# Reordered steps of five engine programs between a mixture-of-experts layer and the next attention

### What is the reference?

```python
x = _layernorm(x + _L0_attn_ref(x, ...))            # A0: 32 heads of 16, causal
x = _layernorm(x + _L0_xattn_ref(x, ctx, ctx))      # AC: autocorrelation by FFT, top 9 lags ("mixture")
x = _layernorm(x + _L0_ffn_ref(x, ...))             # MOE: below
x = _layernorm(x + _L1_attn_ref(x, ...))            # A1: q/k layernorm, ALiBi
x = _layernorm(x + _L1_xattn_ref(x, ctx, ...))      # XA
x = _layernorm(x + _L1_ffn_ref(x, ...))             # FF

def _L0_ffn_ref(x, base_W, gate_W, lora_A, lora_B):  # 28 experts, top 2, rank 8
    base = xf @ base_W.T
    logits = xf @ gate_W.T
    top_vals, top_idx = jax.lax.top_k(logits, TOP_K)
    top_probs = jax.nn.softmax(top_vals / TEMP, axis=-1)
    gate_full = jnp.zeros((N, N_EXPERTS)).at[jnp.arange(N)[:, None], top_idx].add(top_probs)
    h = jnp.einsum('nd,erd->ner', xf, lora_A)
    h = h * (gate_full * SCALING)[:, :, None]
    return base + jnp.einsum('ner,eor->no', h, lora_B)
```

### Which lines change?

Nothing is added or removed; six places in the orders of four engines change. TensorE sums the last mixture before it transposes trip 1's gated values. ScalarE norms trip 0's tiles ahead of trip 1's exponentials, and does its A1 step `FIRST + 6` ahead of `gated_split(3)`. GpSimd splits all pieces of the q, k and v weights, 11 to 13, before `rstd` of trip 0, where it split only piece 11 before. VectorE adds the last mixture before the low half of trip 1's gated values.

```diff
@@ -1198,8 +1198,8 @@
             each(experts_out, 0)
             each(gates_and_rank, 1)
             each(base, 1)
+            shifted_sum(B - 1)
             each(gated_to_rank, 1)
-            shifted_sum(B - 1)
             each(x_to_features, 2, MOE, 0)
             each(experts_out, 1)
             pe.wait_ge(w_split, FREE + PIECES_QKV1)
@@ -1601,8 +1601,8 @@
             each(gated_split, 0)
             each(xT_split, 1, MOE, 0)
             norm_mixture(B - 3)
+            close_layer(0)
             each(gate_exp, 1)
-            close_layer(0)
             each(gated_split, 1)
             each(xT_split, 2, MOE, 0)
             norm_mixture(B - 2)
@@ -1618,9 +1618,9 @@
                 attention_step(1, i)
             close_layer(2)
             each(gate_exp, 3)
-            attention_step(1, FIRST + 5)
+            for i in range(FIRST + 5, FIRST + 7):
+                attention_step(1, i)
             each(gated_split, 3)
-            attention_step(1, FIRST + 6)
             close_layer(3)
             for i in range(START + 1, DRAIN + 1):
                 attention_step(1, i)
@@ -1918,10 +1918,9 @@
             rstd_mixture(B - 3)
             shift_products(B - 1)
             rstd_mixture(B - 2)
-            piece(B + 3)
+            for p in range(B + 3, 2 + 3 * KT):
+                piece(p)
             each(rstd, MOE, 0)
-            for p in range(B + 4, 2 + 3 * KT):
-                piece(p)
             rstd_mixture(B - 1)
             for p in range(2 + 3 * KT, 4 + 3 * KT):
                 piece(p)
@@ -2349,8 +2348,8 @@
             close_layer(0)
             each(top_gates, 1)
             each(gated, 1)
+            add_mixture(B - 1)
             each(gated_split, 1)
-            add_mixture(B - 1)
             each(xT_split, 2, MOE, 0)
             attention_step(1, FIRST)
             close_layer(1)
```

### What did one profiled run look like?

The page is one execution under the profiler, slowest core; times in us unless marked ns, Lnnn a source line. Parts: engine busy times, 40 slices in busy tenths (PEclk is TensorE's granted clock), DMA queues, the critical chain, the costliest instruction groups (busy, mean ns, idle before and its releaser), DMA issues.

```text
span 941.1 us, 21348 instructions
## 1 busy us (share of the span) xinstructions
PE 866.8 (92%) x8680; PEld 693.1 (74%) x8680; DVE 582.3 (62%) x1506; ACT 396.0 (42%) x976; POOL 341.5 (36%) x356
## 2 busy tenths in 40 slices
PE   4799999797898999889999898999999999999995
PEld 3677777565444777667777677888988898888983
DVE  3445566557696567545666543897376747764765
ACT  2434443342555333233434243553454364526532
POOL 1111223257887556555777355770000100010001
PEclk9899999998899999989999899999999999999998
DMA  8101000122222030000000011231000010000001
GB/s 309 53 19 26 20 14 20 41 81 79 86 90 67 15 99 18 10 17 17 23 20 17 16 36 48 88 104 35 23 2 1 1 46 1 2 1 23 2 2 45
DMA packets 20945, 38.09 MB, mean 40 GB/s; under 512 B 3232, under 2 KB 7456, under 8 KB 20336
## 3 DMA queue, kind: packets, MB, share of 16 engines
q1 hardware_dynamic: 20848, 36.73, 12.6%
HBM read 30.20 MB, written 2.10 MB: 34 GB/s over the span
## 4 chain that ended last, share of the span: by engine, by line
PE 74%; DVE 11%; POOL 6%; issue 3%; DMA 2%; ACT 2%; SPq 2%; POOLq 0%; DVEq 0%; ACTq 0%
PE bank L736 16%; PE bank L737 15%; PE bank L738 14%; PE bank L855 7%; PE bank L1119 6%; PE bank L876 3%; DVE tank L2256 2%; PE bank L829 2%; PE bank L814 2%; PE bank L860 1%; DVE tank L2266 1%; PE bank L990 1%; DMA br_row<-br_dram 1%; DVE tank L2046 1%; SPq L661 1%
## 5 line engine op out<-in xcount | busy, mean ns | idle before, releaser
L736 PE MATMUL bank<-wr,hTl 128*128 128x512 f32 (+3 forms) x472 | 190.3, 403 | 10.2 <-DVE wr L1990 8.1
L737 PE MATMUL bank<-wr,hTh 128*128 128x512 f32 (+3 forms) x472 | 180.6, 383 | 0.0
L738 PE MATMUL bank<-wr,hTh 128*128 128x512 f32 (+3 forms) x472 | 180.1, 381 | 0.0
L2046 DVE TENSOR_REDUCE tank<-bank 128x4 f32<-128x512 f32 x128 | 82.4, 686 | 69.7 <-PE bank L829 69.7
L736 PEld LDWEIGHTS bank<-wr,hTl 128*128 128x128 f32 (+1 forms) x472 | 89.7, 190 | 34.9 <-issue 17.8
L1358 ACT ACTIVATE pT<-bank 128x512 f32<-128x512 f32 x128 | 69.5, 595 | 96.9 <-PE bank L829 96.9
L738 PEld LDWEIGHTS bank<-wr,hTh 128*128 128x128 f32 (+1 forms) x472 | 89.6, 190 | 17.5
L737 PEld LDWEIGHTS bank<-wr,hTh 128*128 128x128 f32 (+1 forms) x472 | 90.0, 191 | 14.9 <-issue 1.2
L855 PE MATMUL bank<-qk 32*128 32x128 f32 x1024 | 78.9, 295 | 15.4 <-DVE tank L2046 5.8
L855 PEld LDWEIGHTS bank<-qk 32*128 32x128 f32 x1024 | 66.2, 196 | 31.6 <-issue 24.6
L860 PE MATMUL bank<-qk 32*128 32x128 f32 x1024 | 77.9, 292 | 0.3 <-DMA qk<-tank 0.3
(11 more groups left out here) (234 smaller groups left out, 1895.8 us busy)
## 6 DMA issues: line engine op xcount, KB each, us to landing
raw<-w_qkv_dram SPq DMA_DIRECT2D x12, 256.0 KB, 3.1
raw<-w_xq_dram SPq DMA_DIRECT2D x16, 192.0 KB, 2.3
raw<-w_xo_dram SPq DMA_DIRECT2D x12, 256.0 KB, 2.8
x_all<-x_dram SPq DMA_DIRECT2D x8, 256.0 KB, 11.4
cin<-ctx_dram SPq DMA_DIRECT2D x8, 256.0 KB, 3.1
qk<-extra_dram SPq DMA_DIRECT2D x128, 16.0 KB
cin<-ctxT_dram SPq DMA_DIRECT2D x8, 256.0 KB, 2.9
out_dram<-x_all SPq DMA_DIRECT2D x8, 256.0 KB, 2.0
```

The lines of the kernel that those rows point to most:

```text
L736: mm(dst, lhs[1], rhs[0], start=start, stop=False)
L737: mm(dst, lhs[0], rhs[1], start=False, stop=False)
L738: return mm(dst, lhs[0], rhs[0], start=False, stop=stop)
L2046: v.tensor_reduce(nm[b % 2][:, at:at + KT], s_bank[n][:, :].rearrange("p (m t) -> p m t", m=KT), AX, ALU.max, negate=True).then_inc(max_re ...
```

### How fast was the old version?

| | |
|---|---|
| time of the profiled execution | 942.86 us |
| its span | 941.1 us |
| mean granted TensorE clock | 0.971 |
| busy: PE / DVE / ACT / POOL | 92% / 62% / 42% / 36% |
| chain that ended last, by engine | PE 74%, DVE 11%, POOL 6%, issue 3%, DMA 2%, ACT 2% |
| `norm_x`, two tiles, one after the other (L1305) | 1.51 us |
| `rstd`, one tile (L1764, L1769) | 0.55 + 0.27 us, 0.17 us between |
| `gate_exp`, one slot (L1467) | 0.32 us |
| `gated`, one slot (L2212 to L2216) | from 331.34 to 332.44 us |
| `qk_split`, mean of one of its two activations (L1337) | 775 ns |

### Faster or slower?

The kernel now needs 1.1% more time.

The changed kernel takes 954.9 us (median of 4, 952.87 to 955.94) where the kernel before takes 943.12 us (median of 4, 942.82 to 944.56). Twelve executions of the changed kernel have a mean of 954.0 us; by these the ratio is 1.0112, with a 95% interval of 1.0093 to 1.0133: slower, and slower than the range that was forecast. The profiled execution took 953.89 us, with a span of 952.1 us and a mean granted clock of 0.965.

The account below looks back on a forecast made before the run. The prediction took TensorE to bound the kernel, so its waits count in full. It added 6.5 us at trip 1 and 0.9 us at trip 3 to reach 950.8 us, with 948.3 to 952.8 us expected 8 times in 10.

Parts of the forecast that it names:

- The chain at trip 1: GpSimd, ScalarE and TensorE at trip 1: rstd starts at 339.0, TensorE waits about 4.9 us, A1 rows 6.5 us later.
- the load: Weight piece 12 on GpSimd, ahead of the rstd of trip 0: it waits for its DMA until 335.14 us.
- way to the other side: GpSimd at trip 0: piece 12 lands much earlier, rstd there by 332, about 943.0 us; no separate chance given.
- The move at trip 3: ScalarE's two 0.775 us activations ahead of gated_split(3): TensorE waits 1.4 us more, about half perhaps won back.
- the moved sum of the last mixture: TensorE at trip 1: this sum starts some 0.6 us earlier, ends near 338.2, then TensorE idles until 343.1.
- Sum: 6.5 + 0.9 = 7.4 us: Whole kernel: 6.5 us from trip 1 plus 0.9 us from trip 3, 7.4 us in all, giving 950.8 us.

### Why the direction was right and the time was not

**The main cause.** The changed kernel is slower because a chain from a weight load to TensorE was closed. On GpSimd, two weight pieces were put ahead of the rstd of trip 0, and the first of them waits for its DMA; on ScalarE, the norm that needs this rstd was put ahead of trip 1's exponentials. So the gates of trip 1 wait for a weight load with which they have nothing to do. In the changed kernel ScalarE stands 13.70 us for the rstd, VectorE 9.30 us for the exponentials and TensorE 4.0 us for the gated values, and the first rows of the next attention are turned 5.68 us later, counted from the first gated transposes. With the rstd alone put back ahead of the pieces in the changed kernel they are 0.78 us late, and it takes 946.97 us beside 945.24 us of the kernel before (ratio 1.0008, interval 0.9986 to 1.0031). With the exponentials alone put back they are 1.72 us late (949.62 us, ratio 1.004). So either half of the pair without the other costs the A1 rows under 2 us.

**The chain at trip 1: right in mechanism, 0.8 us too large.** The first rows of the next attention are called A1 rows here. The prediction had the rstd start 9.3 us later, a wait of 4.9 us before the gated transposes and the A1 rows 6.5 us later; measured were 4.0 us and 5.68 us. The term that was off is the load: the time of the kernel before was taken over for it, where GpSimd went on at 335.14 us, 6.5 us after the issue. In the changed kernel that was 5.0 us, and in the six traces of the experiments 5.1 to 6.1 us. The prediction's way to the other side needed the rstd there by 332 us; it began at 336.55 us. Experts_out started at 343.85 us, 1.6 us ahead of the forecast place (346.4 us less the 0.97 us by which this trace is ahead), and then took 3.6 us for the forecast 2.8 us, its first matmuls at the lower clock: the granted clock was 0.61 from 343 to 346 us.

**The move at trip 3: right that it costs, wrong that half is won back, 0.2 us too small.** ScalarE's whole attention step now stands ahead of the split of the gated values. The prediction had 1.4 us and about half of them won back, but put 0.9 us in its sum, where half is 0.7 us. The wait before experts_out grew from 0.70 to 1.82 us, the delay by 1.06 us, and none of it came back: with that move alone in the kernel before it was 1.10 us, and that kernel is slower by a ratio of 1.0028 (1.0003 to 1.0053).

**That the moved sum of the last mixture doesn't cost here: right.** It was counted as starting 0.6 us earlier and waiting for nothing; it started 0.44 us earlier and waited for nothing. With only GpSimd's and ScalarE's moves at trip 1 made in the kernel before, and the swaps on TensorE and VectorE left out, it took 956.29 us and its A1 rows were 10.22 us late, against 5.99 us with the swaps as well: 4.2 us, of which 1.9 us are a load that came later and the sum at a lower clock, and the rest is wait that the swaps hide. Only where the wait isn't there do they cost about 0.8 us, for the wait of 0.94 us before experts_out that stays when the rstd is put back.

**The step that failed: "Sum: 6.5 + 0.9 = 7.4 us".** The two terms measured 6.74 us together, and 7.09 us in a second trace; the sum lacked a term, the clock. It took all of TensorE's other work at the clock that the one trace of the kernel before had. In the changed kernel experts_out of trip 3 ran at 1.2 GHz for most of its length, its first matmuls 0.43 us apart where they were 0.24 us apart at 2.4 GHz, and the way from there to the next turned A1 rows took 1.57 us longer. The second stretch, from these rows to the second key transposes of A1, took 1.26 us more. The tail, the last 21 us of the kernel before, took 1.8 us more, and its last large products 2.09 us for 1.41 us. Only the first of the three stands behind a wait that the change made longer; ahead of the second there are 2.81 us of wait in both kernels. The windows of the changed kernel (from and to, length, busy time of PE, PEld, DVE, ACT and POOL with their instructions, then granted clock, DMA share and GB/s) for experts_out, for the second stretch, and for 8 us of the tail:

```profile
378.96:382.50 3.54, 3.54 (x9) 2.82 (x10) 1.22 (x3) 0.00 (x0) 0.00 (x0) 0.57 0.07 19
394.00:400.00 6.00, 6.00 (x35) 4.67 (x35) 1.29 (x2) 1.84 (x3) 5.73 (x8) 0.51 0.00 0
```

```profile
938.00:946.00 8.00, 5.66 (x14) 2.19 (x13) 4.41 (x17) 2.65 (x8) 2.44 (x6) 0.58 0.09 34
```

The same places in the kernel before:

```profile
373.20:376.70 3.50, 3.50 (x15) 2.87 (x16) 1.91 (x6) 1.11 (x2) 0.00 (x0) 1.00 0.03 7
386.40:392.70 6.30, 6.27 (x41) 4.80 (x42) 1.29 (x2) 1.85 (x3) 6.03 (x8) 0.73 0.00 0
929.00:935.00 6.00, 3.75 (x13) 1.66 (x13) 4.26 (x17) 1.86 (x7) 1.92 (x5) 0.92 0.12 45
```

The books of the two profiled executions: 6.74 (order) + 1.57 + 1.26 + 1.8 (clock) + 0.6 (small differences in between) = 12.0 us from the first gated transposes to the end, less 0.97 us by which the changed one got there earlier, gives the 11.0 us between the spans.

These two traces overstate the clock's share, since the one of the kernel before was at the fast end of its executions. The forecast stood on 943.38 us, from three executions; 38 later ones of the same kernel have a mean of 944.7 us and a mean granted clock of 0.969, from 0.961 to 0.976. Sixteen of the changed kernel have 954.2 us and 0.965. A fit with one slope to all 98 executions of all kernels with a clock on record gives 0.53 us for 0.001 of clock, and puts the changed kernel 7.2 us above the kernel before at the same clock. So the miss, as an estimate from these executions: 943.4 + 1.3 (the kernel before is slower on average than in its first three executions) + 7.2 (order) + 2.2 (lower clock) = 954.1 us. The order's part was forecast as 7.4 us; it is the other two parts, 3.5 us together, that the forecast lacked, and the first of them is luck of a small sample, or a difference between chips; it isn't the change.

**What stays open.** Why the clock is lower on average in the changed kernel (0.965 for 0.969), and how much of this the new order causes. At experts_out of trip 3 a fall was seen in three traces of the five that had the longer wait of 1.82 us, and in none of the three with 0.70 us. The three with a fall also had a wait of 1.93 us or more at trip 1, and the two with the longer wait and no fall 0.94 us or none, so the traces don't tell whether chance or the earlier wait decides. The second stretch took 1.0 to 1.6 us longer in all seven other traces than in the one trace of the kernel before, those with one small move too. The tail was slow in four traces of eight, both of the changed kernel among them; all four had the late rstd of trip 0, and one trace with it had a fast tail. It wasn't tried to hold the clock up in these waits.

### What carries over to other kernels?

Before an instruction is moved ahead of another on an in-order engine, look up what it waits for, and what that waits for in its turn: two moves on two engines, worth +1.7 and +0.8 us at the first rows of the next attention when only one of them is in, cost 5.7 us together because they closed a chain from a weight load to the critical engine. A load that is prefetched for later belongs behind the small operations that somebody is waiting for; the 2 us of rstd fitted into GpSimd's wait for the DMA. And executions of one unchanged kernel differed by 9 us with the mean granted clock; so a forecast of the time needs a range for the clock beside the sum of the waits, wider upwards than the 2.0 us given here; and two kernels are best compared at the same mean clock or from an instruction ahead of the change.

### What did the runs show of the hardware that was not expected?

**The same wait, with and without a fall of the clock.** With the same wait of 1.82 us in front of the same 12 matmuls (experts_out of trip 3), the way to the next turned rows took 9.77 and 9.75 us in two kernels and 11.34, 11.31 and 11.31 us in three traces, with granted clocks of 1.00 and of 0.57 in its first 3.5 us (the kernel before with trip 3's move alone, and the changed kernel). The traces also differ in what TensorE did some 35 us earlier: those with the fall had waited 1.93 us or more at trip 1, the others 0.94 us or less. And 38 executions of the kernel before had mean granted clocks from 0.961 to 0.976. The Trainium skill, page "TensorE: Matmul & The Clock Gate", section "What's actually happening", says that the monitor behind the clock gate runs freely and doesn't start anew with the kernel, so that the point of a change of level varies from run to run. The spread of the 38 executions agrees with that; the equal waits that ended differently don't single it out, as the earlier wait may have decided them.

**VectorE slowed by GpSimd.** With the rstd put back, a VectorE operation on 28 columns that takes 0.24 us took 1.11 us, while GpSimd's subtraction of two SBUF tensors ran beside it:

```profile
335.24 1.27 POOL L1794 TENSOR_TENSOR wr<-raw,wr 128x512 fp32r<-128x512 f32 x1
335.43 1.11 DVE L2215 TENSOR_SCALAR gates<-gates,stats 128x28 f32<-128x28 f32 x1
```

VectorE's 1.11 us end at 336.54, within 0.03 us of the end of GpSimd's 1.27. The Trainium skill, page "SBUF — State Buffer", section "SBUF: two separate sides", has one port pair that the two engines share, held for a whole instruction by the one that started first, where VectorE's operation is of a kind that needs it; the trace agrees, with VectorE's start 0.19 us behind GpSimd's and its end at the same time. It cost nothing here, as TensorE was still at the last mixture's sum.
